# Experts to layer 1's attention by token halves, last weights' loads behind the fetch, more dummy products on TensorE

**Trace summary.** How to read it: one execution, slowest core, us unless ns; L and a number is a source line. 1 busy time by engine, 2 the same in 40 slices (tenths; PEclk the granted TensorE clock), 3 DMA queues, 4 the chain that set the end, 5 groups by cost and what they waited for, 6 DMA issues and landing times.

```text
span 646.9 us, 13518 instructions
## 1 busy us (share of the span) xinstructions
PE 568.4 (88%) x5390; PEld 360.5 (56%) x5391; DVE 329.9 (51%) x524; ACT 231.9 (36%) x367; POOL 96.4 (15%) x77
## 2 busy tenths in 40 slices
PE   9998999999999996969999999999988974689505
PEld 6765665656656563867455555555566654566201
DVE  1346543465544553363433444334325789765796
ACT  0243334334433333220433344333321362463524
POOL 0011121111211111002122122221130004603000
PEclk9999999999999998977999999999979997799658
DMA  9003224041440400023000000000026000000001
GB/s 347 30 25 149 68 121 184 8 182 33 153 149 38 186 0 16 14 62 97 19 33 24 24 32 32 32 25 24 25 70 208 0 2 2 1 2 1 0 0 62
DMA packets 11420, 40.12 MB, mean 62 GB/s; under 512 B 2042, under 2 KB 5810, under 8 KB 10114
## 3 DMA queue, kind: packets, MB, share of 16 engines
q1 hardware_dynamic: 9570, 34.76, 15.0%
q0 software_dynamic: 1824, 4.98, 2.3%
HBM read 35.28 MB, written 4.46 MB: 61 GB/s over the span
## 4 chain that ended last, share of the span: by engine, by line
PE 43%; issue 38%; DVE 10%; POOL 4%; DMA 3%; ACT 2%; POOLq 0%; SPq 0%; DVEq 0%; ACTq 0%
PE ps L605 13%; PE ps L638 8%; PE ps L274 4%; POOL arena L1500 3%; PE ps L623 2%; PE ps L708 2%; PE ps L423 2%; DVE experts L1325 2%; PE ps L258 2%; DMA arena<-ys 1%; PE ps L514 1%; PE ps L266 1%; PE ps L756 1%; PE ps L598 1%; DMA arena<-hs,row_in 1%
## 5 line engine op out<-in xcount | busy, mean ns | idle before, releaser
L605 PE MATMUL ps<-experts,arena 128*64 x304 | 97.0, 462 | 1.2 <-ACT arena L915 1.2
L608 PE MATMUL ps<-arena 128*64 128x352 f32 x304 | 97.0, 462 | 0.0
L448 PE MATMUL ps<-hn,arena 128*128 128x480 f32 x192 | 83.8, 579 | 3.6 <-ACT arena L842 1.2
L1080 DVE TENSOR_TENSOR arena<-ps,arena 128x480 f32<-128x480 f32 x32 | 19.5, 652 | 88.0 <-PE ps L462 88.0
L605 PEld LDWEIGHTS ps<-experts,arena 128*64 128x64 f32 x304 | 40.0, 137 | 42.1 <-issue 26.3
L638 PE MATMUL ps<-experts,arena 128*64 x228 | 54.6, 390 | 4.8 <-issue 2.3
L514 PE MATMUL ps<-arena 128*128 128x480 f32 x128 | 57.4, 593 | 1.4 <-ACT arena L876 1.1
L448 PEld LDWEIGHTS ps<-hn,arena 128*128 128x128 f32 x192 | 34.4, 189 | 42.5 <-issue 32.6
L1500 POOL TENSOR_TENSOR arena<-arena,stat 128x960 f32<-128x960 f32 x16 | 28.8, 1798 | 186.5 <-DVE stat L1093 186.5
L640 PE MATMUL ps<-hn,arena 128*64 128x256 f32 x228 | 54.7, 391 | 0.0
L274 PE MATMUL ps<-mean_w 128*128 128x128 f32 x318 | 49.3, 320 | 1.1 <-DVE eps L1049 1.1
(11 more groups left out here) (209 smaller groups left out, 942.7 us busy)
## 6 DMA issues: line engine op xcount, KB each, us to landing
experts<-experts_dram SPq DMA_DIRECT2D x8, 2176.0 KB, 8.7
arena<-w_qkv_dram SPq DMA_DIRECT2D x8, 512.0 KB, 3.5
arena<-w_out_dram SPq DMA_DIRECT2D x8, 256.0 KB, 2.6
arena<-ys SPq DMA_DIRECT2D x4, 480.0 KB, 6.8
experts<-w_up_dram SPq DMA_DIRECT2D x1, 1024.0 KB, 10.8
experts<-w_down_dram SPq DMA_DIRECT2D x1, 1024.0 KB, 12.7
arena<-x_patches_dram SPq DMA_DIRECT2D x2, 480.0 KB, 4.7
arena<-x_patches_dram SPq DMA_DIRECT2D x1, 960.0 KB, 7.1
```

Source lines behind the costliest of these rows:

```text
L448: mm = pe.matmul(bank(banks[n]), w_qkv[:, k, col:col + P], hn[:, k, c * GC:(c + 1) * GC, 0:GRP], start=(k == 0), stop=(k == DK - 1))
L605: pe.matmul(ps[0:HALF, j, 0:FH], x_T[:, b, k, 0:HALF], experts[:, e, k * 2 * F + j * FH:k * 2 * F + (j + 1) * FH], start=(k == 0), stop=(k ...
L608: mm = pe.matmul(ps[HALF:P, j, 0:FH], x_T[:, b, k, HALF:P], up_b[:, k, j * FH:(j + 1) * FH], start=(k == 0), stop=(k == DK - 1))
L1080: dve.tensor_tensor(sc[:, c, :, r, 0:GRP], bank(2 + r).rearrange("p (g k) -> p g k", g=GC), mask0[:, i, r, :].unsqueeze(1).broadcast_to([P ...
```

**Old kernel.**

- time, median of 3: 647.63 us
- the profiled execution: time, span: 648.74 us, 646.9 us
- mean granted clock of TensorE: 0.943
- TensorE busy: 568.4 us (88%)
- VectorE busy: 329.9 us (51%)
- ScalarE, GpSimd busy: 231.9 us (36%), 96.4 us (15%)
- DMA: 40.12 MB, mean 62 GB/s

**Computes.**

```python
h = h + moe(layernorm(h))            # each token: sum of its 2 gated expert outputs, plus a bias
x = layernorm(h)                     # (x - mean) / sqrt(var + eps)
qkv = x @ w + b + 2.0 * (x @ la @ lb)
k, v = fake_quant(k), fake_quant(v)
h = h + (softmax(mask(q @ k.T / 4)) @ v) @ w_proj + ...
h = h + quantised_mlp(h)             # weights scaled by their largest absolute value
```

**Patch.** On the DMA queue, the loads of `b_v`, `w_up` and `w_down` wait for both halves of the fetch. TensorE, VectorE and ScalarE take the first half of the tokens through the mixing and the norm before the second; the second half's variance and spread stand between the first half's projections, and VectorE's maxima of the last weights (`tensor_reduce`) stand ahead of the second half's inverse. The dummy products become 24 before the LoRA products, 24 after them, 24 after the wait for `lora_added`, 8 after the first half's transposes, 12 before its variance and 8 after it; before there were 16 after the LoRA products, 8 between the halves' transposes, 4 before the variances and 4 after each.

```diff
 
 
             sp.wait_ge(down_done, NSLOT)
+            for c in range(NC):
+                sp.wait_ge(got[c], 16 * TOPK)
             sp.dma_start(b_v, a["b_v"]).then_inc(bv_in, 16)
             sp.dma_start(w_up, a["w_up"]).then_inc(ffn1_in, 16)
             sp.dma_start(w_down, a["w_down"]).then_inc(ffn1_in, 16)
@@ -671,6 +673,7 @@
 
 
             pe.wait_ge(att1_in, 48)
+            keep_warm(pe, 24)
             for k in range(DK):
                 for n in range(2):
                     pe.matmul(ps[:, 2 * k + n, 0:384], lora_att_a[:, k * P:(k + 1) * P],
@@ -678,30 +681,32 @@
                 mm = pe.matmul(bank(4 + k, D), lora_proj_a[:, k * P:(k + 1) * P], lora_proj_b, start=True, stop=True)
             mm.then_inc(lora_done, 1)
 
-            keep_warm(pe, 16)
+            keep_warm(pe, 24)
 
             pe.wait_ge(lora_added, 1)
-            for t in range(NT):
-                if t == 4:
-                    keep_warm(pe, 8)
-                pe.wait_ge(y_mixed, t + 1)
-                for m in range(DK):
-                    mm = pe.transpose(ps[:, 2 * (t // 4) + m, (t % 4) * TT:(t % 4 + 1) * TT],
-                                      y_got[0:TT, 0, t, m * P:(m + 1) * P], ident[0:TT, 0:TT])
-                mm.then_inc(y_turned, 1)
-
-
-            for c in range(NC):
-                ln_pe(pe, 2, c, h_after_moe)
-            keep_warm(pe, 4, 0)
-            for c in range(NC):
-                ln_pe_var(pe, 2, c)
-                keep_warm(pe, 4, 0)
-                ln_pe_spread(pe, 2, c)
-            def project_qk1(c):
+            keep_warm(pe, 24)
+            def turn_mixed(c):
+                for t in range(4 * c, 4 * c + 4):
+                    pe.wait_ge(y_mixed, t + 1)
+                    for m in range(DK):
+                        mm = pe.transpose(ps[:, 2 * c + m, (t % 4) * TT:(t % 4 + 1) * TT],
+                                          y_got[0:TT, 0, t, m * P:(m + 1) * P], ident[0:TT, 0:TT])
+                    mm.then_inc(y_turned, 1)
+
+            turn_mixed(0)
+            keep_warm(pe, 8)
+            ln_pe(pe, 2, 0, h_after_moe)
+            turn_mixed(1)
+            keep_warm(pe, 12, 0)
+            ln_pe_var(pe, 2, 0)
+            keep_warm(pe, 8, 0)
+            ln_pe_spread(pe, 2, 0)
+            ln_pe(pe, 2, 1, h_after_moe)
+
+            def project_qk1(c, parts=range(4)):
 
                 pe.wait_ge(hn_set, 4 + c + 1)
-                for n in range(4):
+                for n in parts:
                     if c == 1 and n >= 2:
                         pe.wait_ge(qk1_copied, 4 + n - 1)
                     for k in range(DK):
@@ -768,7 +773,11 @@
                                            start=True, stop=True)
                 mm.then_inc(pv1_done, 1)
 
-            project_qk1(0)
+            project_qk1(0, (0, 1))
+            ln_pe_var(pe, 2, 1)
+            project_qk1(0, (2,))
+            ln_pe_spread(pe, 2, 1)
+            project_qk1(0, (3,))
             values1(0)
             project_qk1(1)
             scores1(0)
@@ -949,12 +958,12 @@
 
 
             load_table(act, ACT.Sqrt)
-            for c in range(NC):
-                ln_act_square(act, 2, c)
-            for c in range(NC):
-                ln_act_sqrt(act, 2, c)
-            def copy_qk1(c):
-                for n in range(4):
+            ln_act_square(act, 2, 0)
+            ln_act_sqrt(act, 2, 0)
+            ln_act_square(act, 2, 1)
+
+            def copy_qk1(c, parts=range(4)):
+                for n in parts:
                     act.wait_ge(proj1_done, 4 * c + n + 1)
                     src = bank(n if c == 0 else 5 + 2 * (n % 2)).rearrange("p (g t) -> p g t", g=GC)
                     if n < 2:
@@ -1003,7 +1012,9 @@
                 copy_out1(u)
 
             act.wait_ge(inv_set, 2)
-            copy_qk1(0)
+            copy_qk1(0, (0, 1))
+            ln_act_sqrt(act, 2, 1)
+            copy_qk1(0, (2, 3))
             part_keys1(0)
             copy_qk1(1)
             copy_values1(0)
@@ -1299,23 +1310,25 @@
             dve.tensor_scalar(b_q, b_qk[:, 0:2], HD1 ** -0.5, None, ALU.mult).then_inc(inv_set, 1)
 
 
-            for t in range(NT):
-                dve.wait_ge(got[t // 4], 16 * TOPK)
-                row = y_got[0:TT, 0, t, :]
-                dve.tensor_tensor(row, row, y_got[0:TT, 1, t, :], ALU.add).then_inc(y_mixed, 1)
-                if t % 4 == 3:
-                    add_moe(t // 4)
-
-
-            for c in range(NC):
-                ln_dve_center(dve, 2, c, h_after_moe)
-            for c in range(NC):
-                ln_dve_invert(dve, 2, c)
-                ln_dve_scale(dve, 2, c)
-
+            def mix(c):
+                dve.wait_ge(got[c], 16 * TOPK)
+                for t in range(4 * c, 4 * c + 4):
+                    row = y_got[0:TT, 0, t, :]
+                    dve.tensor_tensor(row, row, y_got[0:TT, 1, t, :], ALU.add).then_inc(y_mixed, 1)
+
+            mix(0)
+            add_moe(0)
+            mix(1)
+            ln_dve_center(dve, 2, 0, h_after_moe)
+            add_moe(1)
+            ln_dve_invert(dve, 2, 0)
+            ln_dve_scale(dve, 2, 0)
+            ln_dve_center(dve, 2, 1, h_after_moe)
             dve.wait_ge(ffn1_in, 32)
             for w, wide_w in enumerate((w_up, w_down)):
                 dve.tensor_reduce(q_stat[:, w:w + 1], wide_w, AX.X, ALU.max, apply_absolute_value=True).then_inc(w_max, 1)
+            ln_dve_invert(dve, 2, 1)
+            ln_dve_scale(dve, 2, 1)
 
             def to_levels(x, steps, n):
 
```

**After the run.** The kernel now needs 1.4% more time.

| | before | changed |
|---|---|---|
| time, median | 648.44 us (6 runs, 647.28 to 649.91) | 658.45 us (6 runs, 655.06 to 660.13) |
| ratio, estimated from the single runs (that of the two medians is 1.0154) | | 1.0142, 95% interval 1.0117 to 1.0166 |
| the profiled execution: time, span | 648.74 us, 646.9 us | 659.33 us, 657.5 us |
| mean granted clock of TensorE | 0.943 | 0.935 |
| TensorE busy | 568.4 us | 585.2 us |

A forecast was written before the change was run, and what follows sets the result against it. The prediction took TensorE's in-order queue, with 72 dummies ahead of the first transpose, as the bound: transpose 11.1 to 12.7 us later, then 27.2 instead of 26.8 us, sum +11.5 to +13.1 us; 659.9 us, range 656.5 to 662.5.

The forecast's parts named there:

- The sum: At the second half's projection, on which everything after follows: a delay of +11.5 to +13.1 us.
- one stretch at half clock: In the dummies ahead of the first transpose: at clock 0.50 a dummy costs twice 0.245 us, adding up to 1.6 us.
- The dummy: In TensorE's in-order queue: 0.245 us each, so 72 ahead of the first transpose take 17.6 us instead of 16 dummies' 5.4 us.
- 26.8 us of the kernel before: From first transpose to the second half's projection: 26.8 us before, counted as 27.2 us after the change.
- 28 dummies there instead of 16: Behind the first transpose: these dummies and the norm products between projections cost about what the order by halves saves there.
- The order by halves: Layer norm and projections of half 0 ahead of half 1: undisturbed, worth some 3 us at the second projection.
- the strongest way to the other side: Steady activity lifts the later clock, dummies drain inside waits, leaving only 3 us gain: about 644.5 us; chance of faster 0.03.
- the second half's rows "a few us" sooner: At the fetch of `ys`: with 2 MB of last weights moved behind it, rows should come a few us before 491.28 us.

**Why the prediction was right, and where it was off.**

**The main cause.** 56 more dummy products stand in TensorE's own queue ahead of the transposes, and TensorE takes its products in order. In the kernel before, TensorE waited 1.1 us in front of the first half's transposes and 1.2 us in front of the second half's. With 16 dummies the first transpose starts 10.3 us behind the last expert tile, held by the fetched rows; with 72 it starts after 21.6 us, while its rows had lain ready for 8.2 us (490.27 to 498.44). With the 56 taken out of the changed kernel the time was 648.84 us beside 649.08 us of the kernel before; with the 56 put into the kernel before and nothing else changed it was 656.98 us. With 24 of the 72 taken out it was 653.46 us beside 649.14 us, and the transpose came 5.4 us sooner. The Trainium skill says in "TensorE: Matmul & The Clock Gate", section "Step-by-step: what each phase is for", that TensorE may pull a weight load ahead but keeps its matmuls in program order; the trace agrees, no transpose passed a dummy in these 8.2 us.

**The sum.** The prediction counted the LoRA products and 72 dummies, 21.4 us from the last expert tile to the first transpose (23.0 us with one stretch at half clock), and 27.2 us from there to the second half's projection, together 11.5 to 13.1 us of delay. The profile shows 21.6 us with such a stretch, then 26.2 us, and a delay of 10.9 us. So the mechanism was right and four sizes were off:

- The dummy was taken too dear, at 0.245 us, from the length of a row of 8 (1.96 us). A row's length takes in the end of its last product, which overlaps the next: in the changed kernel the product behind 8 dummies starts after 1.79 us. The first 24 take 5.55 us up to the next product's start, 0.231 us each; over 72 that is 1.0 us less.
- Behind the first transpose the prediction started from 26.8 us of the kernel before (26.6 us with both ends read from the timeline). That holds the 1.2 us of waiting for the second half's rows, which falls away once the transposes come long after the rows. With the early dummies alone in the old order the same way took 25.1 us.
- It counted 28 dummies there instead of 16; the kernel before has 20.
- The order by halves saved less than it counted. Beside the old order with the early dummies alone, the changed kernel has 8 dummies more behind the first transpose, 1.8 us at 0.23 us each, and took 1.1 us longer (26.2 us and 25.1 us): by this estimate the order saves 0.8 us, not some 3 us.

The first three made the forecast too long, the fourth too short. That the first transpose came out near the forecast is in part luck: the dummies were 1.0 us cheaper, and the stretch at half clock, allowed for but not counted on, gave 1.4 us back. The time, 658.45 us, was 1.5 us under the 659.9 us named.

**The clock.** One stretch at half clock was allowed for, up to 1.6 us. It came, but at another place. These are windows of the changed kernel (stretch, then busy us and count of TensorE, its weight loads, VectorE, ScalarE, GpSimd, granted clock, DMA share, GB/s):

```profile
484.00:486.00 2.00, 2.00 (x9) 1.09 (x7) 0.00 (x0) 0.00 (x0) 0.00 (x0) 1.00 1.02 247
486.00:488.00 2.00, 2.00 (x12) 2.00 (x12) 1.90 (x5) 0.00 (x0) 0.00 (x0) 0.60 1.04 226
488.00:490.00 2.00, 2.00 (x12) 2.00 (x12) 2.00 (x9) 0.00 (x0) 0.00 (x0) 0.55 0.91 201
490.00:492.00 2.00, 2.00 (x21) 2.00 (x20) 0.27 (x1) 0.00 (x0) 0.00 (x0) 1.00 0.02 6
...
494.00:496.00 2.00, 2.00 (x21) 2.00 (x20) 0.00 (x0) 0.00 (x0) 0.00 (x0) 1.00 0.99 414
```

At 0.55 to 0.60 granted, 12 of TensorE's records fall into 2 us, at 1.00 there are 21. The 48 dummies behind the LoRA products took 12.61 us instead of 2 x 5.62 us, 1.4 us more. Before, such a stretch lay at 481 to 484 us and cost nothing: it drew the 16 dummies out to 5.44 us, and TensorE still waited 1.1 us for the rows; in the changed kernel without its 56 early dummies the same 16 took 3.84 us at full clock and the wait was 2.9 us. And the new dummies kept no clock that the kernel had use for: from the second half's projection to the end it took 132.9 us, and 132.8 us before. That was the strongest way to the other side that was named, a later part sped up by steady activity, and it did not happen.

**The fetch.** Here a step was wrong: the prediction had the second half's rows "a few us" sooner once the 2 MB of weights no longer ran beside them. With the loads moved alone, the rows came 0.2 us sooner after their issue and the time was 649.43 us beside 649.08 us; over all five profiles with the moved loads it was 10.5 to 10.8 us, beside 10.8 us before. The rows of the DMA issues of the changed kernel show what the move did (KB, us from issue to landing); before, they read 6.8 for `ys`, 10.8 for `w_up` and 12.7 for `w_down`:

```profile
arena<-ys SPq DMA_DIRECT2D x4, 480.0 KB, 6.9
experts<-w_up_dram SPq DMA_DIRECT2D x1, 1024.0 KB, 4.9
experts<-w_down_dram SPq DMA_DIRECT2D x1, 1024.0 KB, 7.0
```

The weights had been waiting behind the fetch, not taking from it: all were issued by SyncE, the fetch first. The Trainium skill, "DMA: Bandwidth & Descriptors", section "Queues, rings and completion order", says that each DMA engine consumes the descriptors of one ring in order; the unmoved 6.8 and 6.9 us agree. The error cost nothing in the sum, since the rows were no longer what TensorE waited for.

**The order by halves.** The prediction gave it some 3 us by itself, eaten again by the dummies behind it. The changed kernel with few dummies shows 1.9 us at the second half's projection (35.00 us against 36.94 us before, behind the last expert tile). Some 0.9 us of that can be its 4 dummies fewer, so the order and the late loads together are worth 1.0 to 1.9 us in that profile, an estimate. The 12 later dummies take 1.9 us back (36.93 us against 35.00 us). In the times neither is seen: 649.32 us with few dummies and 648.84 us with the 12 later ones, beside 649.08 us. Why the profiled 2 us are missing in the median stays open; the profiled run, 645.42 us, was the second fastest of ten, and single runs of the kernel before range from 644.72 to 651.51 us.

**The account** at the second half's projection, by differences of the profiles: order by halves, late loads and 4 dummies fewer -1.9 us, 12 later dummies +1.9 us, 56 early dummies +10.9 us, together +10.9 us.

**What to carry to other kernels.**

A dummy product is work in the engine's own queue: it costs nothing only as far as it fits into time in which the engine would have waited, so add up that wait from the timeline before choosing how many. Look at the idle time in front of the first real product behind the dummies: some idle time there means that they fit, none means that each further one is paid in full (here 0.22 us each). Taking a time over from the profile before, take out of it the waits that the change removes. Moving a load behind another of the same issuing queue gained nothing here for the one that was first already; the landing times of both in the rows of the DMA issues show who waits for whom.

**What the runs showed of the hardware.**

The granted clock fell to half (1.2 GHz) without a gap in TensorE's work ahead of it. In the changed kernel TensorE was busy from 472.37 us on: with products of the last expert tile, from 476.80 us with 24 dummies, and from 482.35 to 485.99 us with the LoRA products, which have 16 rows only. The clock was 1.00 from 476.1 to about 486.4 us and then 0.50 until about 489.8 us, through dummies that ran back to back. In six of the seven profiles it falls at the end of the LoRA products or amid them: at about 480.9 us before, at their end; at 479.7 us with the loads alone moved, 1.8 us before they end, and there it stays low until 486.4 us. With the 56 early dummies taken out it did not fall at all, 1.00 from 481 to 487 us (columns as in the windows above):

```profile
481.00:487.00 6.00, 3.69 (x32) 3.50 (x32) 2.80 (x9) 0.00 (x0) 1.98 (x2) 1.00 0.81 210
```

That kernel and the one with few dummies have the same program up to this point, and the second has the low stretch (479.6 to 483.0 us). So the difference is from execution to execution; in these profiles neither more dummies kept the stretch away nor did fewer bring it. The Trainium skill, "TensorE: Matmul & The Clock Gate", section "What's actually happening", says that the clock is set by how busy TensorE has been of late; here it fell with the engine busy by the profile, and what tells these products from others was not tried.

The fetch, in rows of 1 KB, kept the DMA engines of the changed kernel busy to a share of 1.02 to 1.04 at only 226 to 247 GB/s (484 to 488 us), and the weights behind it, in rows of 8 KB, moved at 414 GB/s at a share of 0.99. That the length of the rows makes the difference was not tried by itself.
